# State-space layer: the split of its weights moved to GpSimd and VectorE, all falls and the groups' scaling to ScalarE

**Trace summary.** The page is one execution under the profiler, slowest core; times in us unless marked ns, Lnnn a source line. Parts: engine busy times, 40 slices in busy tenths (PEclk is TensorE's granted clock), DMA queues, the critical chain, the costliest instruction groups (busy, mean ns, idle before and its releaser), DMA issues.

```text
span 493.5 us, 8017 instructions; the slowest of 8 cores (477.8 to 493.5 us)
## 1 busy us (share of the span) xinstructions
PE 462.8 (94%) x2873; PEld 383.1 (78%) x2873; DVE 377.0 (76%) x689; ACT 347.1 (70%) x579; POOL 251.0 (51%) x143
## 2 busy tenths in 40 slices
PE   8989998999979999999999999989999989898894
PEld 7978756999779899988779779758788777563783
DVE  3577676757689869679869679768889899775595
ACT  1345755433467999999988997896876996749453
POOL 0010050000012669788978796685867884864180
PEclk9999999999999999999999999998999999899998
DMA  7788993999964485876888989879676786447000
GB/s 200 220 252 258 265 226 69 247 260 258 289 231 142 135 248 170 259 207 206 203 277 239 265 268 271 181 234 285 137 260 189 230 306 213 142 152 262 0 1 23
DMA packets 32679, 102.15 MB, mean 207 GB/s; under 512 B 3600, under 2 KB 3728, under 8 KB 32608
## 3 DMA queue, kind: packets, MB, share of 16 engines
q1 hardware_dynamic: 21168, 75.08, 47.4%
q10 hardware_dynamic: 11296, 25.89, 22.2%
q0 software_dynamic: 176, 0.67, 0.7%
HBM read 101.27 MB, written 0.26 MB: 206 GB/s over the span
## 4 chain that ended last, share of the span: by engine, by line
PE 33%; DVE 22%; ACT 17%; DMA 17%; issue 6%; POOL 4%; ACTq 1%; DVEq 0%; POOLq 0%
DMA raw_ring<-w_x 8%; PE bank L1456 6%; DMA raw_ring<-w_B 5%; ACT w_hi L912 5%; PE bank L83 5%; PE bank L85 5%; PE bank L84 5%; DVE w_lo L513 3%; DVE x_conv_and_silu L703 3%; POOL w_lo L415 3%; PE bank L1436 2%; PE bank L1329 2%; DVE ternary L653 2%; PE bank L1249 2%; ACT stream L936 2%
## 5 line engine op out<-in xcount | busy, mean ns | idle before, releaser
L415 POOL TENSOR_TENSOR w_lo<-raw_ring,w_hi 128x1024 fp32r<-128x1024 f32 x62 | 157.1, 2554 | 136.3 <-DVE w_hi L497 78.1
L83 PE MATMUL bank<-x_turned_hi,w_hi 128*128 128x256 f32 x436 | 125.5, 288 | 3.4 <-DVE x_turned_lo L557 1.8
L84 PE MATMUL bank<-x_turned_lo,w_hi 128*128 128x256 f32 x436 | 123.3, 283 | 0.0
L85 PE MATMUL bank<-x_turned_hi,w_lo 128*128 128x256 f32 x436 | 123.1, 282 | 0.0
L912 ACT ACTIVATE w_hi<-raw_ring 128x1024 fp32r<-128x1024 f32 x75 | 77.3, 1050 | 22.4 <-DMA raw_ring<-w_x 15.1
L703 DVE SCALAR_TENSOR_TENSOR x_conv_and_silu<-bank,par,x_conv_and_silu 128x255 f32<-128x255 f32 (+2 forms) x192 | 77.4, 471 | 17.4 <-ACT x_conv_and_silu L1049 17.2
L83 PEld LDWEIGHTS bank<-x_turned_hi,w_hi 128*128 128x128 f32 x436 | 83.3, 191 | 7.3 <-DVE x_turned_lo L557 2.6
L84 PEld LDWEIGHTS bank<-x_turned_lo,w_hi 128*128 128x128 f32 x436 | 83.4, 191 | 1.0 <-issue 0.2
L85 PEld LDWEIGHTS bank<-x_turned_hi,w_lo 128*128 128x128 f32 x436 | 83.4, 191 | 0.0
L1456 PE MATMUL bank<-whole_ring,y_turned 128*128 128x512 f32 x128 | 58.9, 605 | 0.7 <-DMA whole_ring<-w_out 0.7
L653 DVE SCALAR_TENSOR_TENSOR ternary<-stream,thr,above 128x1024 fp8e4<-128x1024 f32 x24 | 38.9, 1643 | 24.1 <-ACT above L950 24.0
(11 more groups left out here) (189 smaller groups left out, 963.0 us busy)
## 6 DMA issues: line engine op xcount, KB each, us to landing
stream<-w_D ACTq DMA_DIRECT2D x48, 512.0 KB, 6.6
raw_ring<-w_x SPq DMA_DIRECT2D x32, 512.0 KB, 5.2
raw_ring<-w_gate SPq DMA_DIRECT2D x32, 512.0 KB, 7.3
whole_ring<-w_out SPq DMA_DIRECT2D x32, 512.0 KB, 7.8
raw_ring<-w_B SPq DMA_DIRECT2D x17, 512.0 KB, 7.8
raw_ring<-w_A SPq DMA_DIRECT2D x15, 512.0 KB, 5.9
whole_ring<-w_bc SPq DMA_DIRECT2D x8, 512.0 KB, 8.1
whole_ring<-w_fuse SPq DMA_DIRECT2D x4, 512.0 KB, 7.3
```

Of the source, the lines that this page charges most:

```text
L83: pe.matmul(out, lh, rh, start=start, stop=False)
L84: pe.matmul(out, lh, rl, start=False, stop=False)
L85: return pe.matmul(out, ll, rh, start=False, stop=stop)
L415: g.tensor_tensor(split_tile(w_lo, *n), wtile(*n), f32(split_tile(w_hi, *n)), ALU.subtract)\
```

**Old kernel.**

| what | before |
|---|---|
| median of 3 runs | 494.34 us (490.95 to 497.66) |
| profiled execution, time and span of its slowest core | 495.4 us, 493.5 us |
| spans of the 8 cores | 477.8 to 493.5 us |
| TensorE busy | 462.8 us (94%) |
| VectorE busy | 377.0 us (76%) |
| ScalarE busy | 347.1 us (70%) |
| GpSimd busy | 251.0 us (51%) |
| chain that ended last, by engine | TensorE 33%, VectorE 22%, ScalarE 17%, DMA 17%, GpSimd 4% |

**Reference program.**

```python
proj = hidden_states @ in_proj_w.T                  # 512 -> gate 8192, xBC 8192 + 2*8*128, dt 128
gate, xBC, dt = split(proj)
x, Bm, Cm = split(silu(conv4(xBC)))                 # 128 heads of 64; 8 groups with B and C of 128
dt = clip(softplus(dt + dt_bias)); cs = cumsum(dt * A)      # chunks of 128 tokens
Lmat = where(tri, exp(cs[l] - cs[s]), 0)            # per head
Y = (C @ B.T * Lmat) @ (x * dt) + state of the chunk before + x * D
yg = Y * silu(gate)
rstd = rsqrt(mean(yg ** 2 per group of 1024) + 1e-5)
out = ((yg * rstd) * norm_w) @ out_proj_w.T
```

**Modification.** From step 1 of the layer on, GpSimd casts the high parts of the x and gate tiles and VectorE subtracts the low parts, one at a time between its other steps: a gate tile after the x of half q-1 is scaled, a gate tile after the first convolution, an x tile before the second, and an x tile after the decays. In step 0 the two tiles stay as they were. ScalarE makes all eight falls and one exponential over all of them, and scales the group's y by its rstd; VectorE makes none of these any more. One wait is added ahead of VectorE's x_tokens, and the waits on the removed semaphore go.

```diff
@@ -415,6 +415,12 @@
                 g.tensor_tensor(split_tile(w_lo, *n), wtile(*n), f32(split_tile(w_hi, *n)), ALU.subtract)\
                  .then_inc(S.split_lo, 1)
 
+            def high(k):
+
+                n = split_order[k]
+                wait_split(g, k)
+                g.tensor_copy(split_tile(w_hi, *n), wtile(*n)).then_inc(S.split_hi, 1)
+
             g.wait_ge(S.hid_done, 1)
             g.dma_start(lora_left[:, :], dram["lora_left"]).then_inc(S.lora_in, 16)
             g.dma_start(lora_raw[:, 0:2 * B_TILES * P], dram["lora_right"][:, 0:2 * B_TILES * P]).then_inc(S.lora_in, 16)
@@ -428,7 +434,10 @@
             g.wait_ge(S.ones_set, 2)
             for q in range(HALVES + 1):
                 for k in split_beside(q):
-                    low(k)
+                    if q:
+                        high(k)
+                    else:
+                        low(k)
                 if q % 2 == 0 and q >= 4:
                     group_rstd((q - 4) // 2)
                 if q >= 2:
@@ -726,14 +735,9 @@
             def per_head(t, j):
                 return t[:, HPH * j:HPH * (j + 1)].unsqueeze(2).broadcast_to([P, HPH, HEAD_DIM])
 
-            def seg(j):
-                v.wait_ge(S.cs_mm, 2 * j + 2)
-                for h in range(HPH // 2):
-                    ins = v.tensor_scalar(E[j % 2][:, h, :], bank[6][:, P * h:P * (h + 1)],
-                                          cs_t[:, HPH * j + h:HPH * j + h + 1], 0.0, ALU.subtract, ALU.min)
-                ins.then_inc(S.seg_done, 1)
-
             def x_tokens(j):
+                if j >= 2:
+                    v.wait_ge(S.y_inside, j - 1)
                 v.wait_ge(S.turn_mm, 2 * j + 2)
                 v.tensor_tensor(by_head(xps[:, j % 2, :]), by_head(bank[4][:, :]), per_head(past_t, j), ALU.mult)\
                  .then_inc(S.xps_done, 1)
@@ -742,7 +746,7 @@
                  .then_inc(S.xD_done, 1)
 
             def decays(j):
-                v.wait_ge(S.exp_done, 2 * j + 2)
+                v.wait_ge(S.exp_done, j + 1)
                 v.wait_ge(S.cb_done, 2 * (j // 2) + 2)
                 v.tensor_tensor(E[j % 2][:, :, :], E[j % 2][:, :, :], G[:, (j // 2) % 2, P:N].unsqueeze(1).broadcast_to([P, HPH, P]),
                                 ALU.mult).then_inc(S.m_done, 1)
@@ -761,11 +765,6 @@
                 v.tensor_tensor(yg[:, (j // 2) % 2, HC * (j % 2):HC * (j % 2 + 1)], bank[7][:, :], xD[:, j % 2, :], ALU.add)\
                  .then_inc(S.y_inside, 1)
 
-            def group_scale(g):
-                s = g % 2
-                v.wait_ge(S.grstd_done, g + 1)
-                v.tensor_scalar(yg[:, s, :], yg[:, s, :], grstd[:, s:s + 1], None, ALU.mult).then_inc(S.yn_done, 1)
-
             def y_turned(g):
                 for b in range(2):
                     v.wait_ge(S.yT_mm, 2 * g + b + 1)
@@ -777,15 +776,21 @@
                      .then_inc(S.yT_done, 1)
 
             for q in range(HALVES + 1):
+                tiles = split_beside(q)
+                gates, xs_next = (tiles[:2], tiles[2:]) if q else ([], [])
                 if q == TOTAL_13:
                     sum_sizes(0, PARTS_13)
                 elif q == TOTAL_2:
                     sum_sizes(1, PARTS_2)
                 if 1 <= q <= HALVES:
-                    seg(q - 1)
                     x_tokens(q - 1)
+                    if q == 1:
+                        v.wait_ge(S.split_lo, nth["x", 3] + 1)
+                    low_of(gates[0])
                 if q < HALVES:
                     x_conv(q, 0)
+                if 1 <= q <= HALVES:
+                    low_of(gates[1])
                 if q == 0:
                     dt_chain()
                     cs_split()
@@ -803,12 +808,16 @@
                         cb_move(q // 2)
                     elif q // 2 + 1 < GROUPS:
                         bc_conv(q // 2 + 1)
+                if xs_next:
+                    low_of(xs_next[0])
                 if q < HALVES:
                     x_conv(q, 1)
                 if 2 <= q <= HALVES:
                     y_of(q - 2)
                 if 1 <= q <= HALVES:
                     decays(q - 1)
+                if xs_next:
+                    low_of(xs_next[1])
                 if q % 2 and q >= 5:
                     y_turned((q - 5) // 2)
                 if q == 0:
@@ -816,8 +825,6 @@
                 if q < HALVES:
                     for i in quant_beside(q):
                         quantise(i)
-                if q % 2 == 0 and q >= 4:
-                    group_scale((q - 4) // 2)
 
             y_of(HALVES - 1)
             for i in quant_beside(HALVES):
@@ -825,7 +832,6 @@
             y_turned(GROUPS - 2)
             for i in quant_beside(HALVES + 1):
                 quantise(i)
-            group_scale(GROUPS - 1)
             y_turned(GROUPS - 1)
             for i in quant_beside(HALVES + 2):
                 quantise(i)
@@ -1065,20 +1071,23 @@
 
             def falls(j):
 
-                a.wait_ge(S.cs_mm, 2 * j + 2)
                 if j >= 2:
                     a.wait_ge(S.y_mm, 2 * j - 2)
-                for h in range(HPH // 2, HPH):
-                    ins = a.activation(E[j % 2][:, h, :], bank[7][:, P * (h - HPH // 2):P * (h - HPH // 2 + 1)], ACT.Relu,
+                for h in range(HPH):
+                    if h % 4 == 0:
+                        a.wait_ge(S.cs_mm, 2 * j + h // 4 + 1)
+                    ins = a.activation(E[j % 2][:, h, :], bank[6 + h // 4][:, P * (h % 4):P * (h % 4 + 1)], ACT.Relu,
                                        scale=-1.0, bias=cs_t[:, HPH * j + h:HPH * j + h + 1])
                 ins.then_inc(S.falls_done, 1)
 
             def decay_exp(j):
-                a.wait_ge(S.seg_done, j + 1)
-                half = HPH // 2
-                a.activation(E[j % 2][:, 0:half, :], E[j % 2][:, 0:half, :], ACT.Exp).then_inc(S.exp_done, 1)
                 a.wait_ge(S.falls_done, j + 1)
-                a.activation(E[j % 2][:, half:, :], E[j % 2][:, half:, :], ACT.Exp, scale=-1.0).then_inc(S.exp_done, 1)
+                a.activation(E[j % 2][:, :, :], E[j % 2][:, :, :], ACT.Exp, scale=-1.0).then_inc(S.exp_done, 1)
+
+            def group_scale(g):
+                s = g % 2
+                a.wait_ge(S.grstd_done, g + 1)
+                a.activation(yg[:, s, :], yg[:, s, :], ACT.Copy, scale=grstd[:, s:s + 1]).then_inc(S.yn_done, 1)
 
             def squares(j):
                 a.wait_ge(S.yg_done, j + 1)
@@ -1090,12 +1099,8 @@
                              accum_out=ss[:, (j // 2) % 2, j % 2:j % 2 + 1]).then_inc(S.squared, 1)
 
             for q in range(HALVES + 1):
-                tiles = split_beside(q)
-                gates, xs_next = (tiles[:2], tiles[2:]) if q else ([], tiles)
                 if q == HALVES:
                     falls(q - 1)
-                for k in gates:
-                    high(k)
                 if q == 0:
                     softplus()
                     a.wait_ge(S.split_hi, nth["x", 3] + 1)
@@ -1108,8 +1113,6 @@
                     a.activation(past_w[:, :], cs[:, 0:P], ACT.Exp, scale=-1.0, bias=cs[:, P - 1:P]).then_inc(S.dt_a, 1)
                 if q >= 3:
                     squares(q - 3)
-                if q and xs_next:
-                    high(xs_next[0])
                 if q and q <= HALVES:
                     load_after("quant", quant_beside(q - 1))
                 next_group = q // 2 + 1 if q % 2 and q // 2 + 1 < GROUPS else None
@@ -1124,8 +1127,6 @@
                         bc_taps(next_group)
                     tap(q, 2)
                     tap(q, 3)
-                if q and xs_next:
-                    high(xs_next[1])
                 if q < HALVES:
                     if q == 0:
                         bc_silu(0)
@@ -1144,6 +1145,8 @@
                         load_after("size", [i])
                     for i in quant_beside(q):
                         sign(i)
+                if q % 2 == 0 and q >= 4:
+                    group_scale((q - 4) // 2)
             to_widen = iter(range(WIDE_A))
 
             def widen(n):
@@ -1163,6 +1166,7 @@
                 sign(i)
             squares(HALVES - 1)
             load_after("quant", quant_beside(HALVES + 1))
+            group_scale(GROUPS - 1)
             for i in quant_beside(HALVES + 2):
                 widen(2)
                 sign(i)
@@ -1400,7 +1404,6 @@
                 if j >= 2:
                     pe.wait_ge(S.y_inside, j - 1)
                 elif j:
-                    pe.wait_ge(S.seg_done, 1)
                     pe.wait_ge(S.falls_done, 1)
                 if j == 0:
                     pe.wait_ge(S.pick_set, CPARTS)
@@ -1424,7 +1427,6 @@
 
             def y_products(j):
                 g = (j // 2) % 2
-                pe.wait_ge(S.seg_done, min(j + 2, HALVES))
                 pe.wait_ge(S.falls_done, min(j + 2, HALVES))
                 if j == HALVES - 1:
                     pe.wait_ge(S.y_inside, j)
```

(2 more changed lines are left out.)

**Predicted.** TensorE's bound in the state-space layer stays, with VectorE bounding the layer's end; 5 us back from holes less 1 us for a tighter VectorE gives 490 us, range 479 to 503.

**Effect.** Slower: a run takes 2.7% more time than it did.

The changed kernel takes 507.78 us (median of 4 runs, 506.45 to 509.04) against 494.6 us before (4 runs, 490.95 to 497.66): 1.027 of the time before, 95% interval 1.019 to 1.034. It is slower, by about 13 us. In some executions the cores of one die run at a lower clock and the time is some per cent longer; the medians given for the experiments leave these out.

What follows compares the result with a forecast made beforehand.

Steps and rivals of the forecast that it cites:

- VectorE would get 2.9 us more per half: State-space layer: VectorE takes four low parts, 5.4 us, and gives up four falls and half a scaling, 2.5 us.
- the direction on the other two engines: Per half of the layer, ScalarE loses 4.2 us of casts and gets lighter; GpSimd has 4.5 us for 10.4.
- 1.34 us for a low part: Price of each of VectorE's four low parts per half, 5.4 us together.
- 16.9 us of work against a mean half of 17.1 us: VectorE in each half of the layer goes from 14.0 us to this, as full as TensorE but not clearly fuller.
- 1 us into the sum for a tighter VectorE: Loss over the layer because VectorE becomes nearly full, set against 5 us won back.
- the scaling that it gives up: VectorE gives up half a scaling of 2.23 us per half of the layer.
- the casts 1.13 us each: GpSimd's four new casts per half, priced like its casts of the same width from fp8, 4.5 us together.
- 5 us back from holes of TensorE: Gain over the layer where TensorE isn't busy, holes of 2.7 us in 25 at worst.
- the end of the layer would about break even on VectorE: Last two halves: two low parts instead of four, 2.7 us; VectorE wins up to 0.9 us where a scaling fell.
- the way to a slower kernel: VectorE, waiting in order for GpSimd's casts: 0.8 us more in sixteen halves, 507 us; slower by over 2% chance 0.20.

**Why the prediction was wrong.**

The prediction said 490 us, and the kernel took 507.78 (494.6 before). The main cause: VectorE, which works in program order, can't fit its work and its waits into the short steps of the layer (a step is one half of eight heads; times are of a core that was little disturbed). In steps 1 to 6 its work went from 74.48 to 97.05 us, and those steps lasted 94.3 us before; they now last 103.6. The second of them lost nothing; in the other five 4.3 us of the 9.3 lost are work beyond their old length and 5.0 are VectorE's waits for other engines. In steps 14 and 15, full before with 30.18 of 30.8 us, it went to 34.00 of 34.0. These eight steps hold 12.5 of the layer's 13.6 us.

That VectorE is the engine was shown by taking time off it in two different places: with the low parts formed at half width the kernel took 488.31 us (491.48 before), and with the low parts whole but the convolution of x shortened by about 1.6 us a step it took 491.02 us (492.46 before). In both, all falls and the scaling stayed on ScalarE. That the waits are a part of the loss was shown for steps 3 to 5: with GpSimd casting the first gate tile of a step ahead of its gating of y, 3.2 of their 5.4 us came back, and in what was left VectorE was busy for 49.05 of 50.22 us. For the other steps the division is read from one trace and was not tested.

- The prediction said that VectorE would get 2.9 us more per half. Over the fifteen steps it got 2.8 (256.13 against 214.46 us), and the direction on the other two engines held too. One price in it was right by luck: 1.34 us for a low part was a mean that a single one of 5.72 us had lifted, the others of that width taking 1.22 to 1.23. In the layer the mean came to 1.32, as eight of sixty took 2.0 us.
- It then set 16.9 us of work against a mean half of 17.1 us, called VectorE as full as TensorE but not clearly fuller, and put 1 us into the sum for a tighter VectorE. This is the step that failed: the layer lost 13.6 us. The steps are not alike: before, the first six lasted 14.7 to 17.4 us, with no output product before the sixth, the next seven 16.35 to 20.07. And VectorE's gain isn't even: the scaling that it gives up, counted as 1.1 us per half, falls only once into the first six steps (1.77 us), so that these got 3.8 us each on average, 22.6 in all where it had 19.8 free. Work that a mean step nearly holds doesn't fit there, and the slack of the long steps wasn't lent to the short ones, since TensorE fills those (126.84 of 127.10 us). The sum also left no room for VectorE's waits.
- It gave the casts 1.13 us each. Undisturbed they take 1.04, on average 1.29; GpSimd did become light, from 251.0 to 194.5 us. Nothing came of it: what counted in the short steps was not how much GpSimd did but that the first cast stood behind its gating of y.
- It expected 5 us back from holes of TensorE, read as 2.7 us in 25 on the slowest core. On a little disturbed core the seven long steps had a hole of 0.26 us in 127.10; they lasted 126.6 to 131.4 us on the eight cores, so the larger holes belonged to a few of them. After the change they lasted 127.4 to 129.2: the longest got 2 us shorter, and the short steps lost far more. The gain could be had, though: with the low parts at half width these steps took 126.6 us on all eight cores, VectorE was busy for 108.72 us of them on one, and the kernel was 3 us faster than before. Whether the lighter VectorE alone closed the holes was not tried.
- It said that the end of the layer would about break even on VectorE, as the last two halves have two low parts instead of four. Steps 14 and 15 lost 3.2 us: VectorE was full there already, and step 14 still has four low parts.
- As the way to a slower kernel it named VectorE that, with in-order waits for GpSimd's casts, can't run so full: 0.8 us more in each of sixteen halves, and 507 us. That was the cause, and nearly the time, 507.78 us. That the sum met it was luck: the loss was on average 1.6 us in each of the first six and the last two steps (none in the second), and 0.2 in the others. It was given one chance in five.
- The falls, the exponential and the scaling moved alone cost as well: 500.95 us against 491.48, with 95.72 us of ScalarE's work in the same six steps. The split moved alone cost more, 521.15 us in a single run. Together they cost less than the split alone, because the falls and the scaling leave VectorE. Each part of the change loads the engine that the other part relieves.
- The waits for GpSimd's casts, which it blamed in that branch, were a real part. With the first gate tile cast ahead of the gating of y, steps 3 to 5 got 1.0 to 1.3 us shorter, more than half of what they had lost, by less waiting and a first low part of 1.5 us instead of 2.03. But the gating then stood behind casts that waited for their tiles, and the kernel took 511.49 us.

**What to carry to other kernels.**

Before work is moved to an engine, add up that engine's work step by step and set it against the length of each step, not the sum against the stage: VectorE's busy share of 76% over the whole kernel hid six steps with 19.8 us free for the 22.6 that came, and two that were full. Leave room for waits on top, as an engine that works in program order still has some when it is nearly full. If an engine is suspected of being the limit, take time off it at a place that has nothing to do with the change; if the time comes back, it is the engine, not the instruction. Whether it is the engine's work or a loop through it needs another run, one that shortens the loop and leaves the work. And when two parts of a change load two engines, run each alone: here each was slower by itself.

**What the runs showed of the hardware.**

A low part on VectorE takes 1.21 us by itself, but 2.03 where it met a GpSimd cast of the same size that had just begun (in one such place the cast began at 211.08 us and the low part at 211.17). GpSimd's first addition of the gating, 128x512, took 1.27 to 1.29 us before where VectorE had no operation with both inputs in SBUF under way, and mostly 2.2 where it had one of 1.21 us; after, with two of them one behind the other, it took 3.23 to 3.34 us in thirteen of sixteen cases. The waiting is about as long as what is left of the other engine's operation. The Trainium skill, SBUF — State Buffer, section Who interferes with whom, says that a VectorE instruction with two SBUF inputs contends with a GpSimd instruction that reads SBUF, that the port pair they share is an exclusive lock, and that the order of issue decides who blocks; these numbers agree. It made the move dearer than the count of instructions: four low parts of 1.21 us would be 4.8 us, their measured mean of 1.32 us makes it 5.3.

On the slowest core after, a low clock followed a wait of TensorE. In 202 to 206 us it was busy for 2.86 of 4 us; in the eight us after that the granted clock was 0.75 and 0.82, so for a part of them it ran at the lower of its two levels, 1.2 GHz:

```profile
202.00:206.00 4.00, 2.86 (x18) 2.24 (x18) 4.00 (x11) 3.97 (x5) 0.53 (x2) 1.00 0.67 245
206.00:210.00 4.00, 3.29 (x10) 2.66 (x11) 4.00 (x10) 1.61 (x3) 0.75 (x1) 0.75 0.95 347
210.00:214.00 4.00, 4.00 (x27) 3.71 (x25) 3.63 (x5) 2.89 (x5) 2.56 (x1) 0.82 0.19 68
```

That step took 20.42 us there and 17.45 us on the little disturbed core, where TensorE also waited (busy for 15.81 us) and the clock stayed at 1.00. It happened in the kernel before as well: on its slowest core TensorE was busy for 1.12 of the 4 us from 330 us on, the clock was 0.59 in the next four, and the step took 24.37 us, against 20.07 on a core at 1.00. So it is a part of why the cores of one execution differ. It isn't the loss, since the core that lost 13.6 us in the layer had a granted clock of 1.00 in all of it.
